# A macaron layer (FFN, Mamba2, FFN) on one core: ScalarE's order between the first FFN and the loop, and in every fourth slot of the loop

## The chip, the cores and the metric

The kernel runs on one core of a Trainium2 chip. The metric is the device time of one execution in microseconds (us), median of the runs shown. Everything is 32-bit.

## The reference, cut to what matters

```python
x = x + 0.5 * ffn(layernorm(x))        # (1, 2048, 256), inner width 688
x = x + mamba2(layernorm(x))
x = x + 0.5 * ffn(layernorm(x))

def ffn(x):                            # weights are decoded: w = lut[idx], 16 values
    return (silu(x @ gate) * (x @ up)) @ down

def mamba2(h):                         # 64 heads of 64, state 128
    gate, hbc, dt = split(h @ in_proj_w)
    x, B, C = split(silu(causal_conv4(hbc) + conv_b))
    dt = softplus(dt + dt_bias);  dA = -exp(A_log) * dt;  cum = cumsum(dA) in chunks
    y = (C B^T * exp(cum_i - cum_j) * dt) x        # inside a chunk, causal
      + exp(cum) * C state                         # state carried over chunks
      + D * x
    hid = y * silu(gate)
    return (hid * rsqrt(mean(hid^2) + eps) * norm_w) @ out_proj_w
```

## The kernel before

The engines run hand-written instruction lists of their own, joined by semaphores. There are four stages: the weights are decoded; the first FFN runs in 24 ticks; the loop computes Mamba2; the second FFN ends the kernel. The kernel uses chunks of 128 tokens and tiles of 512 (4 chunks).

**The loop.** A unit of work v is one pair of heads (128 channels) on one tile of tokens. There are 128 of them: 8 groups of 16, and in a group the tile changes every 4 units (`at_slot`). The loop index s is a *slot*; it runs from -8 to 127, and each engine does in slot s its own step of several units at once:
- TensorE, slot s: `states(s+2)`, `turn_x(s+3)`, `proj_g(s+8)`, `diag(s+1)`, `proj_x(s+8)`, `out_proj(s)`, `off(s+2)`.
- VectorE, slot s: three taps of the convolution of s+7 (L1294, written xs), between them scan steps 0 to 2 of s+2 (L1346, inner), then `skip_path(s+1)` (L1363, written hid), `times_dt` and `to_chunk_end` of s+3 (xdt, xend), scan step 3 of s+2 (L1346, written carry), `masked(s+2)` (L1322, written M: decay times CB, both in SBUF), `scale_off(s+2)` (L1354). In every fourth slot `add_out` follows (mixed).
- GpSimd, slot s: `add_squares(s)` (L1042, squares), every fourth slot `sum_halos`, then `gate(s+1)` (L1056, hid times silu of g), `split_hid(s+1)` (L1007 hid_hi, L1010 hid_lo), and in 11 slots of 16 a piece of the next group's weights (`split_x`: L1017 and L967; `split_g`; `split_wo`). In the last group there are none.
- ScalarE, slot s: `square(s)` (L825, sq), `relus(s+3)` (L848, eight instructions that write M), `evac_g(s+8)` (L830, sg), `evac_x(s+8)` (L862, xs), `exps(s+3)` (L856). evac_x(v) waits for the product (`proj_x(v)`) and, since xs has 7 buffers, for the hid of v-7.

The activation functions need tables; going from exp to silu or back is a table load. So the silus are collected: in slots divisible by 4, called **phase slots** here, ScalarE takes the silus of four g and four x (L834 and L839) at once, and the exps of that slot come after them.

**The filling of the loop.** Slots -8 to -6 (`fill`) and what `prep` adds up to slot -1 hold the rest of the first FFN's work: the root of the last layer norm's variance (L178, ln_sd), the second half of the dt branch (`dt_exp`, `dt_ln`, `dt_sum`, `cum_sums`, `copy_cum`, `to_end_arg`, `decays`, `turn_cum`) and `rows`, which takes cum and its exponential from PSUM to be stored and read back as rows.

The steps that are moved:

```python
                phase = s % GP == 0 and alive(s + 4)
                if phase:
                    for v in range(s + 4 if s < 0 else s + 5, s + 8):
                        silu_g(v)
                    for v in range(s + 4, s + 7):
                        silu_x(v)
```

Of the kernel before, what the change touches and what calls it, by code (L numbers as in the profile page):

```python
# [228 lines left out]
def macaron(nc, x, w_in, conv_w, conv_b, dt_bias, a_log, d_param, norm_w, w_out, lut, gate_idx, up_idx, down_idx, out):  # L229
# [253 lines left out]
    def alive(v):  # L483
        return 0 <= v < ALL
# [14 lines left out]
    with nc.Block() as block:  # L499
# [158 lines left out]
        def _(act):  # L658
# [73 lines left out]
            def dt_ln(b):  # L732
                act.wait_ge(ez1_ready, b + 1)
                nc.scalar.activation(DT[:, batch(b), :], ez1[:], ACT.Ln).then_inc(ln_ready, 1)
# [6 lines left out]
            def rows(b):  # L741

                for i in range(BATCH):
                    act.wait_ge(cum_turned, b * BATCH + i + 1)
                    nc.scalar.activation(zT[0:H, i, :], psum[0:H, ROW_BANKS[b][i], :], ACT.Copy).then_inc(cumT_done, 1)
                    nc.scalar.activation(eT[0:H, i, :], psum[0:H, ROW_BANKS[b][i], :], ACT.Exp).then_inc(cumT_done, 1)

            def before_hi(k):
# [40 lines left out]
            def fill(s):  # L789
                if s == -8:  # L790
                    ln2.scalar_sqrt(act, NT, (NT - 1) * CPT, NC)
                    evac_x(0)
                    evac_g(0)
                if s == -7:
                    evac_x(1)
                    ln2.scalar_hi(act, NT - 1)
                    evac_g(1)
                if s == -6:
                    evac_dt(2)
                    evac_x(2)  # L800
                    evac_dt(3)
                    evac_bc(3, (6, 7))
                    evac_g(2)

            def prep(s):
                if s == -4:
                    silu_bc(3)
                    dt_exp(1)
                if s == -3:
                    evac_B_tok(3, 6)  # L810
                if s == -2:
                    dt_ln(1)
                if s == -1:
                    decays(1)

            def square(v):
# [10 lines left out]
            def evac_g(v, how=ACT.Copy):  # L827
                act.wait_ge(g_proj, nth(v))
                act.wait_ge(hid_done, nth(v - 8))
                nc.scalar.activation(sg[:, v % 8, :], bank(G_BANK), how).then_inc(g_evac, 1)  # L830
# [27 lines left out]
            def evac_x(v):  # L858

                act.wait_ge(x_proj, nth(v))  # L860
                act.wait_ge(v_done, nth(v - 7))
                nc.scalar.activation(xs[:, v % 7, :], bank(X_BANK + v % 2), ACT.Identity,  # L862
                                     bias=conv_b_sb[:, pair_of(v):pair_of(v) + 1],
                                     scale=tap_of(v, TAPS - 1)).then_inc(x_evac, 1)
# [29 lines left out]
            for s in range(-8, ALL):  # L894
                if s < -5:
                    fill(s)
                    continue
                if s == 0:
                    rows(1)
                if alive(s):  # L900
                    square(s)
                phase = s % GP == 0 and alive(s + 4)
                if phase:
                    for v in range(s + 4 if s < 0 else s + 5, s + 8):
                        silu_g(v)
                    for v in range(s + 4, s + 7):
                        silu_x(v)
                elif alive(s + 3):
                    relus(s + 3)
                if alive(s + 8):  # L910
                    evac_g(s + 8, ACT.Silu if phase else ACT.Copy)
                    evac_x(s + 8)
                if phase:
                    silu_x(s + 7)
                    if alive(s + 3):
                        relus(s + 3)
                if alive(s + 3):
                    exps(s + 3)
                prep(s)
                if s == ALL - 3:  # L920
                    rms_sqrt(0)
# [173 lines left out]
        def _(dve):  # L1095
# [361 lines left out]
            for s in range(-8, ALL):  # L1457
                if s == -3:
                    dve.wait_ge(x1_out, 16 * NT)
                    dve.wait_ge(ln2.normed, NC)  # L1460
                    dve.wait_ge(ln2.turned, NT)
                if s == ALL - 3:
                    rms_variance(0)
                if alive(s + 7):
                    conv_tap(s + 7, 0)
                if alive(s + 2):
                    scan(s + 2, 0)
                if alive(s + 7):
                    conv_tap(s + 7, 1)
                if alive(s + 2):  # L1470
                    scan(s + 2, 1)
                if alive(s + 7):
                    conv_tap(s + 7, 2)
                if alive(s + 2):
                    scan(s + 2, 2)
                if alive(s + 1):
                    skip_path(s + 1)
                if alive(s + 3):
                    times_dt(s + 3)
                    to_chunk_end(s + 3)  # L1480
                if s == -1:
                    copy_cum(1)
                    to_end_arg(1)
                if alive(s + 2):
                    scan(s + 2, 3)
                if alive(s + 2):
                    masked(s + 2)
                    scale_off(s + 2)
                if s == ALL - 2:
                    rms_scale(0)  # L1490
                    second_residual(0)
                    third_norm(0)
                if s >= 0 and s % GP == GP - 1:
                    add_out(s)
                prep(s)
# [18 lines left out]
        def _(pe):  # L1514
# [296 lines left out]
            for s in range(-8, ALL):  # L1811
                if s < -5:
                    fill(s)
                    continue
                if alive(s + 2):
                    states(s + 2)
                if alive(s + 3):
                    turn_x(s + 3)
                if alive(s + 8):
                    proj_g(s + 8)  # L1820
                if alive(s + 1):
                    diag(s + 1)
                if s == -1:
                    pe.wait_ge(B_tok_done, NT)
                    pe.wait_ge(CB_done, NT)
                    cum_sums(1)
                    totals(1)
                if s == 0:
                    turn_cum(1)
                if alive(s + 8):  # L1830
                    proj_x(s + 8)
                if s == -5:
                    turn_z(1)
                if s == -3:
                    turn_B(3, 6)
                    make_CB(3, 7)
                if alive(s):
                    out_proj(s)
                if alive(s + 2):
                    off(s + 2)  # L1840
                if ALL - 6 <= s < ALL - 3:
                    sum_squares(s - ALL + 6)
                if s == ALL - 3:
                    turn_mixed(0)
# [44 lines left out]
```

## Time and profile before

| | us |
|---|---|
| median of 3 runs (lowest, highest) | 1329.63 (1329.51, 1329.85) |
| the profiled execution, its own time | 1329.74 |
| its span, first to last instruction | 1328.0 |
| busy TensorE, VectorE, ScalarE, GpSimd | 1281.5, 1185.5, 999.6, 891.7 |
| granted TensorE clock over the span | 0.995 of full |

Busy time is the sum over an engine's instructions. What an instruction waits for before it starts counts as idle; what slows it once it has started counts as busy. In the rows below PE is TensorE, PEld its weight loads, DVE VectorE, ACT ScalarE, POOL GpSimd, SP the engine that issues the DMAs. Times are in us from the start of the span. In a timeline row x3 means three instructions alike, merged, with the time that all of them took, and the bracket gives the idle time ahead and what ended it.

### The profile page before, as it was taken

To read this page: it belongs to the slowest core of one execution; us is meant where nothing else is said; L and a number is where in the kernel's file an instruction comes from. 1 tells how busy PE (TensorE), PEld (TensorE's weight loads), DVE (VectorE), ACT (ScalarE), POOL (GpSimd) and SP (SyncE) were. 2 spreads that over 40 slices of the span, in tenths; PEclk is the share of its full clock that TensorE was granted. 3 is DMA by queue.
4 is the path that set the end of the run, shared out by engine and by line. 5 is a ranking of instruction groups with operands and counts; after the bars stand their busy time and mean duration, and the time that the engine had idled before them with its cause. 6 is when DMAs were issued, how large, how long until landed. Compare 5 with 4: busy or idle time off the path is not lost.

```text
span 1328.0 us, 26759 instructions
## 1 busy us (share of the span) xinstructions
PE 1281.5 (96%) x8784; PEld 1080.8 (81%) x8784; DVE 1185.5 (89%) x2652; ACT 999.6 (75%) x2044; POOL 891.7 (67%) x920
## 2 busy tenths in 40 slices
PE   7999998899999999999999999999999999997998
PEld 7988886678888888887888888888878888876887
DVE  7965577899999999999999999999999999997542
ACT  1135567888888888888888888888888888883442
POOL 1033220279798988888797989888887979785332
PEclk9999999999999999999999999999999999998999
DMA  7031002365654643545655556445445654435000
GB/s 166 2 151 33 17 28 62 73 136 131 112 123 117 133 116 110 119 108 110 114 132 116 120 124 122 122 109 119 108 108 113 132 124 114 104 104 214 16 17 33
DMA packets 98105, 136.49 MB, mean 103 GB/s; under 512 B 23760, under 2 KB 45872, under 8 KB 97840
## 3 DMA queue, kind: packets, MB, share of 16 engines
q1 hardware_dynamic: 97968, 134.78, 42.7%
q8 instruction: 72, 1.18, 0.4%
q14 instruction: 65, 0.53, 0.1%
HBM read 124.78 MB, written 9.96 MB: 101 GB/s over the span
## 4 chain that ended last, share of the span: by engine, by line
PE 71%; DVE 17%; issue 7%; ACT 3%; POOL 1%; DMA 0%; DVEq 0%; POOLq 0%; SPq 0%; ACTq 0%
PE psum L38 15%; PE psum L40 13%; PE psum L39 13%; PE psum L1749 9%; PE psum L1726 7%; PE psum L1738 6%; PE psum L1527 4%; PE psum L1715 4%; DVE inner L1346 2%; DVE xs L1294 2%; DVE xdt L1304 2%; DVE xend L1312 2%; DVE mixed L1376 1%; DVE M L1322 1%; DVE carry L1346 1%
## 5 line engine op out<-in xcount | busy, mean ns | idle before, releaser
L848 ACT ACTIVATE M<-cum_row,cum_table 128x128 f32<-128x128 f32 x1024 | 312.1, 389 | 0.0
L1294 DVE SCALAR_TENSOR_TENSOR xs<-psum,conv_w_sb,xs 128x509 f32<-128x509 f32 (+2 forms) x384 | 282.2, 735 | 0.4
L1056 POOL TENSOR_TENSOR hid<-hid,sg 128x512 f32<-128x512 f32 x128 | 165.6, 1294 | 86.3 <-DVE hid L1363 86.3
L1007 POOL CAST hid_hi<-hid 128x512 fp32r<-128x512 f32 x128 | 194.0, 1516 | 8.2
L1042 POOL TENSOR_TENSOR squares<-squares,sq 128x512 f32<-128x512 f32 x124 | 161.1, 1299 | 53.3 <-ACT sq L825 53.3
L1322 DVE TENSOR_TENSOR M<-M,CB 128x1024 f32<-128x1024 f32 x128 | 187.7, 1467 | 0.0
L862 ACT ACTIVATE xs<-psum,conv_b_sb,conv_w_sb 128x512 f32<-128x512 f32 x128 | 99.1, 774 | 105.0 <-PE psum L40 66.9
L1010 POOL TENSOR_TENSOR hid_lo<-hid,hid_hi 128x512 fp32r<-128x512 f32 x128 | 166.2, 1299 | 10.2
L1749 PEld LDWEIGHTS psum<-M,xdt 128*64 128x64 f32 x2048 | 109.9, 137 | 45.9 <-issue 45.9
L1726 PE MATMUL psum<-xend,B_tok 128*128 128x128 f32 x960 | 132.0, 279 | 10.6 <-DVE carry L1346 9.8
L1749 PE MATMUL psum<-M,xdt 128*64 128x128 f32 x2048 | 140.8, 280 | 0.8 <-DVE psum L1354 0.7
L856 ACT ACTIVATE M<-M 128x1024 f32<-128x1024 f32 x128 | 134.5, 1051 | 0.5
L1726 PEld LDWEIGHTS psum<-xend,B_tok 128*128 128x128 f32 x960 | 117.6, 192 | 16.4 <-DVE xend L1312 8.3
L961 POOL TENSOR_TENSOR ffn_hidden_lo<-ffn_hidden,ffn_hidden_hi 128x512 fp32r<-128x512 f32 x24 | 31.2, 1301 | 132.6 <-ACT ffn_hidden_hi L668 132.6
L1346 DVE SCALAR_TENSOR_TENSOR inner<-inner,decay_table,psum 128x64 f32<-128x64 f32 x512 | 116.7, 267 | 0.0
L38 PE MATMUL psum<-xT_hi,gw_hi 128*128 128x512 f32 x256 | 111.7, 436 | 4.9 <-issue 4.9
L38 PE MATMUL psum<-xT_hi,xw_hi 128*128 128x512 f32 x256 | 113.4, 443 | 0.0
L1738 PE MATMUL psum<-CT,inner 128*128 128x128 f32 x768 | 107.2, 276 | 1.3 <-DVE inner L1346 0.8
L38 PE MATMUL psum<-hid_hi,wo_hi 128*128 128x512 f32 x256 | 100.9, 394 | 4.6 <-issue 3.9
L1738 PEld LDWEIGHTS psum<-CT,inner 128*128 128x128 f32 x768 | 97.6, 191 | 5.6 <-DVE inner L1346 2.1
L40 PE MATMUL psum<-xT_hi,xw_lo 128*128 128x512 f32 x256 | 101.1, 395 | 0.0
L40 PE MATMUL psum<-xT_hi,gw_lo 128*128 128x512 f32 x256 | 100.7, 393 | 0.0
(201 smaller groups left out, 3308.1 us busy)
## 6 DMA issues: line engine op xcount, KB each, us to landing
cum_row<-cum_scratch SPq DMA_DIRECT2D x256, 256.0 KB, 4.7
e_row<-e_scratch SPq DMA_DIRECT2D x256, 128.0 KB, 4.1
xw_raw<-L_attn_in_proj_w_dram SPq DMA_DIRECT2D x32, 128.0 KB, 4.8
wo_raw<-L_attn_out_proj_w_dram SPq DMA_DIRECT2D x32, 128.0 KB, 4.6
gw_raw<-L_attn_in_proj_w_dram SPq DMA_DIRECT2D x16, 256.0 KB, 5.0
x_res<-_attn_hidden_states_dram SPq DMA_DIRECT2D x4, 512.0 KB, 7.8
x_scratch<-x_res SPq DMA_DIRECT2D x4, 512.0 KB, 2.6
x_res<-x_scratch SPq DMA_DIRECT2D x1, 2048.0 KB, 10.5
```

The costliest lines, as they stand in the source:

```text
L38: nc.tensor.matmul(out, l_hi, r_hi, start=start, stop=False, skip_group_check=skip)
L39: nc.tensor.matmul(out, l_hi, r_lo, start=False, stop=False, skip_group_check=skip)
L40: return nc.tensor.matmul(out, l_lo, r_hi, start=False, stop=stop, skip_group_check=skip)
L848: last = nc.scalar.activation(M[:, v % 3, h, c * CH:(c + 1) * CH], cum_row[:, v % 2, h, c * CH:(c + 1) * CH], ACT.Relu, bias=scalar_of(CUM ...
L1007: nc.gpsimd.tensor_copy(hid_hi[:, v % 2, :], hid[:, v % 2, :]).then_inc(hid_hi_done, 1)
L1010: nc.gpsimd.tensor_tensor(hid_lo[:], hid[:, v % 2, :], hid_hi[:, v % 2, :].bitcast(F32), ALU.subtract).then_inc(hid_lo_done, 1)
L1056: nc.gpsimd.tensor_tensor(hid[:, v % 2, :], hid[:, v % 2, :], sg[:, v % 8, :], ALU.mult).then_inc(hid_done, 1)
L1294: nc.vector.scalar_tensor_tensor(xs[:, v % 7, shift:], psum[:, X_BANK + v % 2, 0:TT - shift], tap_of(v, step), xs[:, v % 7, shift:], ALU.m ...
L1322: nc.vector.tensor_tensor(M[:, v % 3], M[:, v % 3], cb, ALU.mult).then_inc(M_done, 1)
L1726: last = nc.tensor.matmul(psum[:, ST_BANK, c * P:(c + 1) * P], B_tok[:, t * CPT + c, :], xend[:, c].rearrange("p h q -> p (h q)"), start=T ...
L1738: last = nc.tensor.matmul(psum[:, Y_BANK, c * CH:(c + 1) * CH], before.rearrange("p h q -> p (h q)"), CT[:, tok:tok + CH], start=(c == fir ...
L1749: last = nc.tensor.matmul(psum[h * HP:(h + 1) * HP, Y_BANK, c * CH:(c + 1) * CH], xdt[:, v % 2, c, h, :], M[:, v % 3, h, c * CH:(c + 1) * CH],
```

## The change

Four things move, no instruction is added or removed.
- `rows` is cut in two: the copies of cum stay where they were, the exponentials (`exp_rows`) of the first half come after evac_x(0) in slot -8, those of the second half after all copies in slot 0.
- In slots up to 0 (`early`) evac_g and evac_x come ahead of relus; in slot -1 evac_x comes after exps. `dt_ln(1)` goes from the end of slot -2 to slot -3, between evac_x and relus.
- In phase slots one silu_x comes first, then evac_g. In the early ones evac_x, three silu_x and the silu_g follow; in the others the three silu_g, evac_x and the three silu_x.
- On VectorE scan step 3 comes ahead of `copy_cum` and `to_end_arg` in slot -1; on TensorE `turn_z(1)` comes ahead of proj_g in slot -5.

```diff
--- before.py
+++ after.py
@@ -743,6 +743,9 @@
                 for i in range(BATCH):
                     act.wait_ge(cum_turned, b * BATCH + i + 1)
                     nc.scalar.activation(zT[0:H, i, :], psum[0:H, ROW_BANKS[b][i], :], ACT.Copy).then_inc(cumT_done, 1)
+
+            def exp_rows(b):
+                for i in range(BATCH):
                     nc.scalar.activation(eT[0:H, i, :], psum[0:H, ROW_BANKS[b][i], :], ACT.Exp).then_inc(cumT_done, 1)
 
             def before_hi(k):
@@ -790,6 +793,7 @@
                 if s == -8:
                     ln2.scalar_sqrt(act, NT, (NT - 1) * CPT, NC)
                     evac_x(0)
+                    exp_rows(0)
                     evac_g(0)
                 if s == -7:
                     evac_x(1)
@@ -808,9 +812,8 @@
                     dt_exp(1)
                 if s == -3:
                     evac_B_tok(3, 6)
-                if s == -2:
-                    dt_ln(1)
                 if s == -1:
+                    evac_x(7)
                     decays(1)
 
             def square(v):
@@ -897,23 +900,34 @@
                     continue
                 if s == 0:
                     rows(1)
+                    exp_rows(1)
                 if alive(s):
                     square(s)
                 phase = s % GP == 0 and alive(s + 4)
+                early = s <= 0
                 if phase:
-                    for v in range(s + 4 if s < 0 else s + 5, s + 8):
-                        silu_g(v)
-                    for v in range(s + 4, s + 7):
-                        silu_x(v)
-                elif alive(s + 3):
+                    silu_x(s + 4)
+                elif alive(s + 3) and not early:
                     relus(s + 3)
                 if alive(s + 8):
                     evac_g(s + 8, ACT.Silu if phase else ACT.Copy)
+                if early and s != -1:
+                    evac_x(s + 8)
+                if s == -3:
+                    dt_ln(1)
+                if phase and not early:
+                    for v in range(s + 5, s + 8):
+                        silu_g(v)
+                if alive(s + 8) and not early:
                     evac_x(s + 8)
                 if phase:
-                    silu_x(s + 7)
-                    if alive(s + 3):
-                        relus(s + 3)
+                    for v in range(s + 5, s + 8):
+                        silu_x(v)
+                    if early:
+                        for v in range(s + 4 if s < 0 else s + 5, s + 8):
+                            silu_g(v)
+                if alive(s + 3) and (phase or early):
+                    relus(s + 3)
                 if alive(s + 3):
                     exps(s + 3)
                 prep(s)
@@ -1478,11 +1492,11 @@
                 if alive(s + 3):
                     times_dt(s + 3)
                     to_chunk_end(s + 3)
+                if alive(s + 2):
+                    scan(s + 2, 3)
                 if s == -1:
                     copy_cum(1)
                     to_end_arg(1)
-                if alive(s + 2):
-                    scan(s + 2, 3)
                 if alive(s + 2):
                     masked(s + 2)
                     scale_off(s + 2)
@@ -1816,6 +1830,8 @@
                     states(s + 2)
                 if alive(s + 3):
                     turn_x(s + 3)
+                if s == -5:
+                    turn_z(1)
                 if alive(s + 8):
                     proj_g(s + 8)
                 if alive(s + 1):
@@ -1829,8 +1845,6 @@
                     turn_cum(1)
                 if alive(s + 8):
                     proj_x(s + 8)
-                if s == -5:
-                    turn_z(1)
                 if s == -3:
                     turn_B(3, 6)
                     make_CB(3, 7)
```

ScalarE in a phase slot of the loop (slot 4), before. L834 is silu of g, L839 silu of x, L830 evac_g, L862 evac_x, L848 relus, L856 exps:

```order
L822 ACTIVATE squares<-hid 128x512
L834 ACT_TABLE_LOAD
L834 ACTIVATE sg<-sg 128x512 x3
L839 ACTIVATE xs<-xs 128x512 x3
L830 ACTIVATE sg<-psum 128x512
L862 ACTIVATE xs<-psum,conv_b_sb,conv_w_sb 128x512
L839 ACTIVATE xs<-xs 128x512
L848 ACTIVATE M<-cum_row,cum_table 128x128 x8
L856 ACT_TABLE_LOAD
L856 ACTIVATE M<-M 128x1024
L825 ACTIVATE sq<-hid 128x512
```

The same in the changed kernel (lines are 3 higher):

```order
L825 ACTIVATE squares<-hid 128x512
L842 ACT_TABLE_LOAD
L842 ACTIVATE xs<-xs 128x512
L833 ACTIVATE sg<-psum 128x512
L837 ACTIVATE sg<-sg 128x512 x3
L865 ACTIVATE xs<-psum,conv_b_sb,conv_w_sb 128x512
L842 ACTIVATE xs<-xs 128x512 x3
L851 ACTIVATE M<-cum_row,cum_table 128x128 x8
L859 ACT_TABLE_LOAD
L859 ACTIVATE M<-M 128x1024
L828 ACTIVATE sq<-hid 128x512
```

Behind evac_x there stood one silu_x, now there stand three; ahead of it six silus and evac_g, now four and evac_g.

ScalarE in slots -3 and -2, before, from relus(0) on:

```order
L848 ACTIVATE M<-cum_row,cum_table 128x128 x8
L830 ACTIVATE sg<-psum 128x512
L862 ACTIVATE xs<-psum,conv_b_sb,conv_w_sb 128x512
L856 ACTIVATE M<-M 128x1024
L716 ACTIVATE B_tok<-psum 128x512
L848 ACTIVATE M<-cum_row,cum_table 128x128 x8
L830 ACTIVATE sg<-psum 128x512
L862 ACTIVATE xs<-psum,conv_b_sb,conv_w_sb 128x512
L856 ACTIVATE M<-M 128x1024
L734 ACT_TABLE_LOAD
L734 ACTIVATE dt_table<-ez 128x512
```

In the changed kernel:

```order
L833 ACTIVATE sg<-psum 128x512
L865 ACTIVATE xs<-psum,conv_b_sb,conv_w_sb 128x512
L734 ACT_TABLE_LOAD
L734 ACTIVATE dt_table<-ez 128x512
L851 ACTIVATE M<-cum_row,cum_table 128x128 x8
L859 ACT_TABLE_LOAD
L859 ACTIVATE M<-M 128x1024
L716 ACTIVATE B_tok<-psum 128x512
L833 ACTIVATE sg<-psum 128x512
L865 ACTIVATE xs<-psum,conv_b_sb,conv_w_sb 128x512
L851 ACTIVATE M<-cum_row,cum_table 128x128 x8
L859 ACTIVATE M<-M 128x1024
```

The evacuations (L833, L865) and the logarithm (L734) stand ahead of relus(0), and exps(0) stands behind a table load.

VectorE in slot -1, before:

```order
L1304 TENSOR_TENSOR xdt<-psum,dt_table 128x512
L1312 TENSOR_TENSOR xend<-psum,to_end_table 128x512
L1213 COPY cum_table<-psum 128x512
L1218 TENSOR_TENSOR zmax<-psum,cum_table 128x512
L1346 SCALAR_TENSOR_TENSOR carry<-inner,decay_table,psum 128x64 x2
L1322 TENSOR_TENSOR M<-M,CB 128x1024
```

In the changed kernel:

```order
L1318 TENSOR_TENSOR xdt<-psum,dt_table 128x512
L1326 TENSOR_TENSOR xend<-psum,to_end_table 128x512
L1360 SCALAR_TENSOR_TENSOR carry<-inner,decay_table,psum 128x64 x2
L1227 COPY cum_table<-psum 128x512
L1232 TENSOR_TENSOR zmax<-psum,cum_table 128x512
L1336 TENSOR_TENSOR M<-M,CB 128x1024
```

The carry, which TensorE's next states waits for, is written ahead of cum_table and zmax.

## Rows read from the trace of the kernel before

**Rows 1.** The page: chain that ended last, by engine

```profile
PE 71%; DVE 17%; issue 7%; ACT 3%; POOL 1%; DMA 0%; DVEq 0%; POOLq 0%; SPq 0%; ACTq 0%
```

**Rows 2.** Stretches: PE, PEld, DVE, ACT, POOL busy (instructions), clock, DMA share, GB/s

```profile
283.93:1153.37 869.44, 862.27 (x6055) 718.05 (x6054) 867.83 (x1971) 764.67 (x1629) 740.12 (x776) 1.00 0.52 117
466.90:588.70 121.80, 120.84 (x851) 100.61 (x850) 121.56 (x276) 107.04 (x229) 104.36 (x110) 1.00 0.47 118
```

**Rows 3.** Waits from 480 to 1180: us in total, times, longest

```profile
ACT xs L862 <- DVE hid L1363: 25.6, 33, 1.2
...
PE psum L1726 <- DVE carry L1346: 5.8, 13, 0.7
```

**Rows 4.** Timeline, ScalarE, a phase slot to the next sq: start, duration

```profile
529.21 1.67 ACT L834 ACTIVATE sg<-sg 128x512 f32<-128x512 f32 x3
530.79 1.66 ACT L839 ACTIVATE xs<-xs 128x512 f32<-128x512 f32 x3
532.35 0.57 ACT L830 ACTIVATE sg<-psum 128x512 f32<-128x512 f32 x1
534.06 0.78 ACT L862 ACTIVATE xs<-psum,conv_b_sb,conv_w_sb 128x512 f32<-128x512 f32 x1 [1.13 <-DVE hid L1363]
534.74 0.62 ACT L839 ACTIVATE xs<-xs 128x512 f32<-128x512 f32 x1
535.25 2.44 ACT L848 ACTIVATE M<-cum_row,cum_table 128x128 f32<-128x128 f32 x8
...
539.97 0.62 ACT L825 ACTIVATE sq<-hid 128x512 f32<-128x512 f32 x1
```

**Rows 5.** Timeline, GpSimd, the two slots behind that phase slot

```profile
540.66 1.29 POOL L1042 TENSOR_TENSOR squares<-squares,sq 128x512 f32<-128x512 f32 x1 [2.13 <-ACT sq L825]
541.91 1.29 POOL L1056 TENSOR_TENSOR hid<-hid,sg 128x512 f32<-128x512 f32 x1
...
546.07 0.40 POOL L1017 CAST xw_hi<-xw_raw 128x256 fp32r<-128x256 f32 x1
...
547.25 1.30 POOL L1042 TENSOR_TENSOR squares<-squares,sq 128x512 f32<-128x512 f32 x1
```

**Rows 6.** Timeline, VectorE, M in the same two slots

```profile
542.68 1.59 DVE L1322 TENSOR_TENSOR M<-M,CB 128x1024 f32<-128x1024 f32 x1
...
550.28 1.21 DVE L1322 TENSOR_TENSOR M<-M,CB 128x1024 f32<-128x1024 f32 x1
```

**Rows 7.** Timeline, VectorE and GpSimd in slot 1

```profile
266.63 1.22 DVE L1322 TENSOR_TENSOR M<-M,CB 128x1024 f32<-128x1024 f32 x1
...
267.05 1.92 POOL L1042 TENSOR_TENSOR squares<-squares,sq 128x512 f32<-128x512 f32 x1 [5.76 <-ACT sq L825]
```

**Rows 8.** Timeline, all engines, slots -3 to 2: waits that move

```profile
228.75 2.43 ACT L848 ACTIVATE M<-cum_row,cum_table 128x128 f32<-128x128 f32 x8
...
232.36 0.16 DVE L1286 COPY halo<-psum 128x3 f32<-128x3 f32 x1 [0.57 <-ACT xs L862]
...
240.16 0.69 DVE L1205 TENSOR_TENSOR dt_table<-dt_table,zmax 128x512 f32<-128x512 f32 x1 [1.39 <-ACT dt_table L734]
...
248.41 1.13 PE L1726 MATMUL psum<-xend,B_tok 128*128 128x128 f32 x8 [2.00 <-DVE carry L1346]
...
251.30 1.09 PE L1749 MATMUL psum<-M,xdt 128*64 128x128 f32 x16
...
270.49 0.16 DVE L1286 COPY halo<-psum 128x3 f32<-128x3 f32 x1 [2.17 <-ACT xs L862]
```

**Rows 9.** Timeline, VectorE and GpSimd while weights are decoded

```profile
20.35 1.64 DVE L1104 TENSOR_SCALAR picked<-gate_idx_sb,lut_sb 128x1536 f32<-128x1536 int32 x1
...
19.81 1.36 POOL L953 TENSOR_TENSOR w_bc_lo<-w_bc_raw,w_bc_hi 128x512 fp32r<-128x512 f32 x1 [16.57 <-ACT w_dt_hi L877]
21.13 1.17 POOL L954 TENSOR_TENSOR w_dt_lo<-w_dt_raw,w_dt_hi 128x128 fp32r<-128x128 f32 x1
```

**Rows 10.** Timeline, GpSimd and VectorE, second slot behind the next phase slot

```profile
577.81 1.30 POOL L1042 TENSOR_TENSOR squares<-squares,sq 128x512 f32<-128x512 f32 x1
...
580.29 1.46 DVE L1322 TENSOR_TENSOR M<-M,CB 128x1024 f32<-128x1024 f32 x1
```

## The prediction

> **What bounds the kernel now.** I read the chain, then the stretches, the waits and last the timelines. The chain that ended last is 71% TensorE [rows 1]. Yet from 283.93 to 1153.37 us, which is most of the loop, TensorE is busy 862.27 of 869.44 us and VectorE 867.83 [rows 2]: two engines are full at once. The waits tell who leads. From 480 to 1180 us TensorE waits 5.8 us in 13 places, 0.7 at most, for VectorE's carry; ScalarE waits 25.6 us in 33 places for VectorE's hid [rows 3]. So ScalarE has time to spare there and VectorE has none: what delays VectorE delays the end.
>
> One wait is hidden in VectorE's own durations. In a phase slot (every fourth slot) evac_x waits 1.13 us for hid, starts at 534.06, and the next slot's sq follows at 539.97, to 540.59 [rows 4]. GpSimd's squares start right after sq, at 540.66, and gate at 541.91 [rows 5]. VectorE's M starts at 542.68, while gate runs, and lasts 1.59 us; the M of the next slot, which meets nothing, lasts 1.21 [rows 6]. The long one ends at 544.27, 1.07 behind gate's end (541.91 + 1.29 = 543.20). So M and a GpSimd operation exclude each other, the one that came later is stretched, and the stretch counts as busy time, not as a wait. The other way round, squares that started at 267.05 inside M last 1.92 us and end 1.12 behind M [rows 7].
>
> **The change part by part.**
>
> *Start-up, slots -8 to 2.* I follow whoever finishes last.
> - The root: rows(0) loses its two exponentials and their table load, which come back behind evac_x(0). VectorE would get the root earlier, but proj_g(1) waits for evac_g(0), and that now stands behind the exponentials: TensorE goes on when it did before. Net nothing.
> - turn_z(1) ahead of proj_g(3), and silu_x(0) ahead of the four silus of g: TensorE reaches turn_x(0) earlier, but in slots -4 and -3 VectorE runs taps, xdt and xend without a pause, so the next link doesn't move. Nothing.
> - Slots -3 and -2: evac_x(5) stood behind relus(0), 2.43 us from 228.75, and VectorE waited 0.57 us for it at 232.36; dt_ln(1) stood a slot later, and VectorE waited 1.39 us for it at 240.16 [rows 8]. Both waits go, 1.96 us. exps(0) comes 3 us later than before, at about 236.5, just when masked(0) wants it.
> - Slot -1: scan 3 now stands before copy_cum and to_end_arg. TensorE waited 2.00 us for its carry at 248.41 [rows 8]; that wait goes. Late next is VectorE's M(1), 2.0 us earlier than before; diag(1), until now held back by the carry to 251.30 [rows 8], follows M(1) and the scaling at about 248.4: 2.9 us earlier.
> - Slots 0 and 1: turn_cum, rows(1), square, the silus, relus(3), exps(3), sq, relus(4), evac_x(9) are the same instructions on ScalarE, back to back, in a new order; their start moves by 2.9 us. evac_x(9), for which VectorE waited 2.17 us until 270.49 [rows 8], moves with them. evac_x(8) comes 5 us earlier, but exps(3) stands behind all silus as before, so most of that is waited away at masked(3).
> - The last evacuation of slot -1 behind exps(2): needed at slot 0, a slot away. Nothing.
>
> Sum of the start-up **-2.9 us**. Its bounds: 0, if exps(0) holds masked(0) for as much as is won, and -5, if evac_x(8)'s gain is kept.
>
> *Phase slots 4 to 116, 29 of them* (120 has no evac_x). In the new order a silu_x, evac_g and three silu_g end at 529.21 + 4 x 0.52 + 0.48 = 531.8, so evac_x still waits for hid, now 2.3 us. But behind it stand three silu_x, where one stood: 2 x 0.52 = 1.04 us more before relus, exps, sq and squares [rows 4]. Whether that costs is decided at M. With hid unmoved sq ends at 541.63 and squares run from 541.71 to 543.00. M wants to start at 542.68, now inside squares and no longer inside gate. If M is let in when squares end, it ends at 543.00 + 1.08 = 544.08, **0.19 earlier** than before, and gate comes behind it.
>
> Is it let in, with gate ready and no pause between the two? One place shows it: VectorE's picked at 20.35 starts inside GpSimd's first subtraction, to 21.17, which a second follows at 21.13; picked ends at 21.99, and the second, a quarter as wide, lasts 1.17 us, to 22.30 [rows 9]. VectorE went between them. The Trainium skill (SBUF — State Buffer, "Who interferes with whom") states that whoever issues first has the shared ports for its whole instruction and the other fully blocks. By that rule M, issued 0.3 us before gate, goes first, and the trace agrees at that one place; were it the other way, the sum would be the first rival's.
>
> GpSimd pays: gate ends at 544.08 + 1.12 = 545.20, and hid_hi and hid_lo follow at full speed, 1.1 us later than before. Where GpSimd then has idle time nothing comes of it. In the second slot behind this phase it has none: with split_x (546.07 to 547.25) squares move from 547.25 to 548.37, gate starts at 549.63 [rows 5], and M, at 550.28 - 0.19 = 550.09 [rows 6], now meets it and ends at 549.63 + 1.29 + 1.08 = 552.00 instead of 551.49: **0.51 later**. Behind the next phase M starts at 580.29 + 0.3 = 580.6 and squares end at about 580.7 [rows 10]: it just makes it. The two phases behind that have no such slot; 0.19 of their gain is left. Per 16 slots -0.19 + 0.51 = +0.32, on the 121.80 us that they take now [rows 2]; seven times, less 0.3 for the last phases, which have no split: **+2.0 us**. Bounds: no gain in the loop can exceed TensorE's idle time, 869.44 - 862.27 = 7.2 us [rows 2]; no loss can exceed 29 x 1.04 = 30.2 us if each silu passes on. I take +2.0, nearer to rows 5, 6 and 9.
>
> Sum: -2.9 + 2.0 = -0.9 on the profiled execution's 1329.74, **1328.8**. The median shown, 1329.63, is 0.1 below that execution, which is nothing here.
>
> **The rivals.**
> - *Gate goes before M* (slower). If the GpSimd operation that is already queued has the ports, M ends 1.07 behind gate as before, but gate is 1.04 later, and VectorE has no idle time to make it up in: 29 x 1.04 = +30.2, less 2.9: 1357. For it: gate starts 0.04 us before squares end, without a gap [rows 5]. Against it: rows 9. It decides from the point where M starts between the starts of squares and gate, which is so in all 29 phases. 12%.
> - *The second slot behind the other phase just misses too* (slower). If M starts 0.1 us after squares end, gate holds it for 1.2 us, of which TensorE's own lateness hides 0.3: 0.9 more per 16 slots, seven times: 1335. The margin is 0.1. 14%.
> - *No penalty for the lag* (faster). GpSimd's lag is worked off or M comes before gate; each phase then gives its 0.19, of which TensorE's waits for carry let some 2 us through, and the start gives 3: 1325. 20%.
> - *The start-up gives nothing*, because exps(0) or the table loads hold VectorE as long as before: 1331.6, inside the forecast's own range.
>
> **How the numbers follow.** A measurement of this kernel can tell about 0.2%, 2.7 us, from no change: under 1327.0 is faster, over 1332.3 slower. The forecast has 54%, its own range is 1326 to 1332.5. Faster: the third rival's 20% and 8 of the forecast's. Slower: the first two rivals' 26% and 4 of the forecast's. Same: 42%. The range leaves out the first rival and the ends of the others: 1325 to 1336.
>
> **What would show it.** Start-up: no wait for dt_table, and slot 2 starts on VectorE at about 267.6 instead of 270.49. Phases: evac_x waits 2.3 us for hid; the M behind a phase ends 1.08 behind squares; gate there lasts 2.4 us instead of 1.28. 16 slots take 122.1 us. The mechanism is wrong if gate keeps its 1.28 us and that M lasts over 2; 16 slots would then take about 126. The start-up is wrong if VectorE waits for exps(0) in slot -2, or if slot 2 isn't 2 to 4 us earlier. The split's part is wrong if the M at 550.28 still lasts 1.21.

## Result, and the profile after

The change makes the kernel slower: 1354.55 us median (1353.83 to 1355.30, 4 runs) beside 1329.74 for the kernel before in the same session, a ratio of 1.0183 with a 95% interval of 1.0171 to 1.0196. That is 24.8 us where -0.9 was forecast; it lies outside the range of 1325 to 1336. The granted clock is 0.992 of full here and 0.995 before; that isn't the cause, since the new steady order alone (below) has 0.995 and loses nearly as much.

The page of the profiled execution (span 1353.6 us against 1328.0): the chain that ended last by engine, then groups (line, engine, operation, out<-in, shape, count | busy us, mean ns | idle before it). Lines of ScalarE are 3 higher than before, those of the other engines 14.

```profile
DVE 37%; issue 20%; PE 20%; ACT 13%; POOL 10%; DVEq 0%; DMA 0%; POOLq 0%; ACTq 0%; SPq 0%
...
L1336 DVE TENSOR_TENSOR M<-M,CB 128x1024 f32<-128x1024 f32 x128 | 203.3, 1589 | 2.7 <-ACT M L859 2.7
```

The same group on the page of the kernel before:

```profile
L1322 DVE TENSOR_TENSOR M<-M,CB 128x1024 f32<-128x1024 f32 x128 | 187.7, 1467 | 0.0
```

TensorE led the chain with 71% before [rows 1]; it has 20% now. Sixteen slots (states(48) to states(64)) as one stretch, with columns as in [rows 2]:

```profile
609.46:735.35 125.89, 122.66 (x851) 100.81 (x849) 124.45 (x277) 106.95 (x229) 104.34 (x110) 1.00 0.50 113
```

They take 125.89 us where they took 121.80 [rows 2], and VectorE, which had 0.24 us idle in them, now has 1.44. The waits from 480 to 1180 us (us in total, times, longest), beside [rows 3]:

```profile
ACT xs L865 <- DVE hid L1377: 77.0, 45, 2.4
...
PE psum L1740 <- DVE carry L1360: 14.4, 33, 0.7
...
DVE halo L1300 <- ACT xs L865: 8.2, 17, 0.5
```

The third row is new. VectorE's first tap of a slot waits for evac_x, 17 times, 0.48 us each. From 297 to 1225 us, with the 3 waits that fall on the tap itself where there is no halo copy, it is 24 times behind the 29 phases and 11.5 us in all; the kernel before has no such wait there. Together with the 15.6 us by which M has grown (203.3 less 187.7) that is 27.1 us; less the 1.8 us that the start-up gives (below) it is 25.3, and the spans differ by 25.6. Of M's growth 14.6 us stand in the slots 4k+2, the second behind each phase: 29 M's take 54.5 us there instead of 39.9.

**One place, from the wait to the stretch.** What follows phase slot 28. ScalarE in slot 29, sq(29) to evac_x(37):

```profile
482.41 0.61 ACT L828 ACTIVATE sq<-hid 128x512 f32<-128x512 f32 x1
482.93 2.43 ACT L851 ACTIVATE M<-cum_row,cum_table 128x128 f32<-128x128 f32 x8
485.27 0.57 ACT L833 ACTIVATE sg<-psum 128x512 f32<-128x512 f32 x1
485.74 0.77 ACT L865 ACTIVATE xs<-psum,conv_b_sb,conv_w_sb 128x512 f32<-128x512 f32 x1
```

VectorE and GpSimd in slot 30:

```profile
486.54 0.16 DVE L1300 COPY halo<-psum 128x3 f32<-128x3 f32 x1 [0.48 <-ACT xs L865]
...
490.52 1.30 POOL L1056 TENSOR_TENSOR squares<-squares,sq 128x512 f32<-128x512 f32 x1
...
491.76 1.29 POOL L1070 TENSOR_TENSOR hid<-hid,sg 128x512 f32<-128x512 f32 x1
...
491.91 2.22 DVE L1336 TENSOR_TENSOR M<-M,CB 128x1024 f32<-128x1024 f32 x1
```

From sq on, ScalarE has no pause. evac_x(37) ends at 486.51 and the tap starts at 486.54, after 0.48 us of waiting. Being late, VectorE reaches M at 491.91, 0.15 us behind the start of gate (491.76 to 493.05): M is held until gate ends and ends 1.08 behind it, 2.22 us long. In the kernel before, M of this slot starts 0.92 us behind the start of gate and lasts 1.44. So two delays meet here: VectorE is 0.48 us late, and gate, which started 0.58 us behind the end of hid, now starts 1.34 behind it. The same place in the kernel before, ScalarE and VectorE:

```profile
482.16 0.77 ACT L862 ACTIVATE xs<-psum,conv_b_sb,conv_w_sb 128x512 f32<-128x512 f32 x1
...
483.64 0.15 DVE L1286 COPY halo<-psum 128x3 f32<-128x3 f32 x1
```

There evac_x(37) ends at 482.93, 0.71 us before VectorE wants it. At the next two phases the spare time is 0.59 and 0.73 us. The change delays it by 1.04 us and brings VectorE there 0.2 us earlier.

**The place on which the prediction argued.** GpSimd and VectorE in slot 37, behind phase slot 36:

```profile
546.96 1.29 POOL L1056 TENSOR_TENSOR squares<-squares,sq 128x512 f32<-128x512 f32 x1 [3.17 <-ACT sq L828]
...
547.94 1.39 DVE L1336 TENSOR_TENSOR M<-M,CB 128x1024 f32<-128x1024 f32 x1
...
548.20 2.28 POOL L1070 TENSOR_TENSOR hid<-hid,sg 128x512 f32<-128x512 f32 x1
```

M waits inside squares, goes ahead of gate, and ends 1.08 us behind squares (548.25 to 549.33); gate ends 1.15 behind M and lasts 2.28 us. That is what the prediction said, and it is so behind 24 of the 29 phases. Behind the other five (52, 68, 84, 100 and 116) it goes the other way. GpSimd and VectorE in slot 53:

```profile
673.31 1.28 POOL L1070 TENSOR_TENSOR hid<-hid,sg 128x512 f32<-128x512 f32 x1
...
673.42 2.25 DVE L1336 TENSOR_TENSOR M<-M,CB 128x1024 f32<-128x1024 f32 x1
```

Here gate starts 0.11 us ahead of M and keeps its 1.28 us, and M is held: 2.25 us instead of the 1.61 of the kernel before. Behind these five phases VectorE doesn't wait for evac_x, which is there 0.7 us early; they are the five of 29 without the wait.

**The start-up.** VectorE in slot 2, and GpSimd's hid_hi beside its last row:

```profile
267.82 0.16 DVE L1300 COPY halo<-psum 128x3 f32<-128x3 f32 x1 [2.30 <-ACT xs L865]
...
273.42 0.61 POOL L1021 CAST hid_hi<-hid 128x512 fp32r<-128x512 f32 x1
...
273.48 1.63 DVE L1336 TENSOR_TENSOR M<-M,CB 128x1024 f32<-128x1024 f32 x1
```

Slot 2 starts at 267.82 instead of 270.49 [rows 8], 2.67 us earlier. Then hid_hi starts 0.06 us before M, and M lasts 1.63 us, 1.08 behind hid_hi's end, instead of 1.22. hid(5), written in slot 4, ends at 288.51 where it ended at 290.31: 1.8 us are left.

### The profile page after: what moved, and what is told of

It reads as the page before. It is cut to its first block, busy times and chain, and to the rows that moved or that the text cites. A ratio compares the mean times of both kernels' runs of the same rounds, so it can differ in the third digit from the quotient of the medians.

```text
span 1353.6 us, 26759 instructions
## 1 busy us (share of the span) xinstructions
PE 1295.8 (96%) x8784; PEld 1085.2 (80%) x8784; DVE 1203.5 (89%) x2652; ACT 999.8 (74%) x2044; POOL 890.3 (66%) x920
## 4 chain that ended last, share of the span: by engine, by line
DVE 37%; issue 20%; PE 20%; ACT 13%; POOL 10%; DVEq 0%; DMA 0%; POOLq 0%; ACTq 0%; SPq 0%
DVE xs L1308 9%; DVE inner L1360 7%; ACT M L851 6%; PE psum L38 4%; PE psum L40 4%; PE psum L39 4%; PE psum L1541 4%; DVE xdt L1318 3%; DVE psum L1368 3%; DVE xend L1326 3%; DVE M L1336 3%; POOL hid L1070 2%; DVE hid L1377 2%; POOL hid_hi L1021 2%; POOL hid_lo L1024 2%
## 5 line engine op out<-in xcount | busy, mean ns | idle before, releaser
L1070 POOL TENSOR_TENSOR hid<-hid,sg 128x512 f32<-128x512 f32 x128 | 189.1, 1478 | 80.9 <-DVE hid L1377 80.8
L1336 DVE TENSOR_TENSOR M<-M,CB 128x1024 f32<-128x1024 f32 x128 | 203.3, 1589 | 2.7 <-ACT M L859 2.7
L865 ACT ACTIVATE xs<-psum,conv_b_sb,conv_w_sb 128x512 f32<-128x512 f32 x128 | 99.0, 773 | 111.2 <-DVE hid L1377 99.5
L1024 POOL TENSOR_TENSOR hid_lo<-hid,hid_hi 128x512 fp32r<-128x512 f32 x128 | 172.6, 1348 | 10.4 <-PE psum L40 0.3
L1021 POOL CAST hid_hi<-hid 128x512 fp32r<-128x512 f32 x128 | 163.5, 1277 | 8.2
L39 PE MATMUL psum<-xT_lo,gw_hi 128*128 128x512 f32 x256 | 101.2, 395 | 0.0
```

The costliest lines, as they stand in the source:

```text
L1021: nc.gpsimd.tensor_copy(hid_hi[:, v % 2, :], hid[:, v % 2, :]).then_inc(hid_hi_done, 1)
L1024: nc.gpsimd.tensor_tensor(hid_lo[:], hid[:, v % 2, :], hid_hi[:, v % 2, :].bitcast(F32), ALU.subtract).then_inc(hid_lo_done, 1)
L1070: nc.gpsimd.tensor_tensor(hid[:, v % 2, :], hid[:, v % 2, :], sg[:, v % 8, :], ALU.mult).then_inc(hid_done, 1)
L1336: nc.vector.tensor_tensor(M[:, v % 3], M[:, v % 3], cb, ALU.mult).then_inc(M_done, 1)
```

## The experiments

Theory A: ScalarE's chain from hid(4k+1) through evac_x and the silus behind it to evac_x(4k+9) has become too long, VectorE waits for its end, and M meets gate because VectorE is late. Theory B: the late sq is the cause, because squares and gate come a microsecond later and VectorE meets them. The kernel before was timed beside each group of runs, at 1330.1 to 1330.9 us.

**Start-up alone, and the steady order alone.** In the one the steady phases have the old order, in the other only slots 4 and on have the new one:

```diff
+                if early:   # the change's order
...
+                else:       # the order before
```

> This is the changed kernel with the old order of ScalarE in the steady phases (slots 4 and on); only the start-up of the change is left. Both theories put the whole loss of 24.8 us (1354.55 against 1329.74) into the steady phases, since the trace of the changed kernel has hid(4) 1.8 us earlier than before: 1327.9 us. If the start-up had a share in the loss, by a shift between the engines that the loop carries on, it would be above 1332. The M behind a phase should meet gate again and end 1.07 behind it, as in [rows 6], and 16 slots should take 121.8 us.

> The kernel before with the new order in the steady phases alone. Both theories: seven times 16 slots at 125.5 us instead of 121.8 give 26 to 27 us on 1329.7, so 1356. If the loss needed the new start-up as well, it would be under 1350.

Measured: 1328.68 us, ratio 0.999 (0.998 to 0.9999), 16 slots 121.82; and 1353.08 us, ratio 1.0176 (1.016 to 1.0191), 16 slots 125.12. The loss comes with the steady order, and the start-up alone is a small gain. The two don't add: 1.0176 times 0.999 is 1.0166, and the change has 1.0183, a difference within the intervals. The traces differ too: with the steady order alone VectorE waits for evac_x behind all 29 phases (13.8 us), and 16 slots take 0.8 us less than in the change, where phase 52 and every fourth phase behind it go the other way in slot 4k+1. Why the new start-up brings that about isn't shown.

**How many silus stand behind evac_x.** In the change three; two, one and none by moving silus of x ahead of it, four by moving one of g behind it:

```diff
                     for v in range(s + 5, s + 8):
                         silu_g(v)
+                    for v in range(s + 5, s + 8 - n):
+                        silu_x(v)
                 if alive(s + 8) and not early:
                     evac_x(s + 8)
                 if phase:
-                    for v in range(s + 5, s + 8):
+                    for v in range(s + 5 if early else s + 8 - n, s + 8):
                         silu_x(v)
```

> The changed kernel, but in the steady phases all silu of x stand ahead of evac_x, none behind it (the change has three there, the kernel before one). Theory A (ScalarE's chain from hid through evac_x, the silus behind it, relus, exps, sq, relus and evac_g to evac_x(4k+9) is what VectorE's first tap of slot 4k+2 waits for): the chain is 1.56 us shorter than in the changed kernel, the wait of 0.48 us is gone, 16 slots take 121.8 us or a little less, 1326 to 1328 us. If the silus do not matter by their place but by what stands ahead of them (evac_g and the three silus of g ahead of evac_x), it stays above 1345.

> The changed kernel with one silu of x behind evac_x in the steady phases, as in the kernel before; against that, only the order of what stands ahead of evac_x differs (evac_g and the silus of g between the silus of x). Theory A: the chain behind evac_x is as long as before, so 1327 to 1329 us as with the old order in the steady phases (1328.7). If the order ahead of evac_x matters, it is above 1332.

> The changed kernel with two silu of x behind evac_x in the steady phases instead of three: ScalarE's chain is 0.52 us longer than in the kernel before, not 1.04. Theory A: the kernel before had some 0.36 us to spare at evac_x(4k+9) (1.04 less the wait of 0.48 and the 0.2 by which the first M behind a phase ends earlier), so little is left of the loss: 1330 to 1336 us. If the loss grew in proportion to the silus behind evac_x, it would be half: 1341 us.

> The changed kernel with four silus behind evac_x, one of g more: ScalarE's chain to evac_x(4k+9) is another 0.52 us longer. If each 0.52 us passes to the end, 29 times: 15 us more, 1369.6 us. Theory A with the exclusion of VectorE and GpSimd: the wait for evac_x grows from 0.48 to 1.0 us, but M of slot 4k+2, which starts 0.15 us behind the start of gate in the changed kernel and lasts 2.2 us, starts 0.67 us behind it and lasts 1.7: half or more of it is taken back, 1356 to 1362 us.

| silus behind evac_x | us | ratio to before (95%) | VectorE's waits for evac_x, us (of 29 phases) | M in all, us |
|---|---|---|---|---|
| 0 | 1325.90 | 0.9971 (0.9960 to 0.9983) | 0 | 184.1 |
| 1 | 1328.70 | 0.9989 (0.9979 to 0.9999) | 0 | 188.3 |
| 2 | 1342.15 | 1.0087 (1.0071 to 1.0102) | 5.4 (14) | 196.5 |
| 3 (the change) | 1354.55 | 1.0183 (1.0171 to 1.0196) | 11.5 (24) | 203.3 |
| 4 | 1366.50 | 1.0269 (1.0254 to 1.0285) | 23.6 (29) | 201.1 |

By the ratios, on 1330 us, the steps are 2.4, 13.0, 12.8 and 11.4 us; 29 times 0.52 us would be 15.1. So up to one silu they cost little, and from the second on four fifths of each pass to the end. The last two columns together grow by 13.6, 12.9 and 9.9 us from one silu to two, to three and to four. What stands ahead of evac_x has no part: one behind gives the same in the new order as in the old (1328.68). My two numbers from theory A, 1330 to 1336 for two and 1356 to 1362 for four, are both too low. With two behind, VectorE waits for evac_x(4k+9) behind 14 of the 29 phases. Behind the other 15 evac_x is in time (0.6 to 0.7 us to spare), and yet the slots are longer. GpSimd and VectorE in slot 49 show why:

```profile
637.81 1.28 POOL L1072 TENSOR_TENSOR hid<-hid,sg 128x512 f32<-128x512 f32 x1
...
638.34 1.83 DVE L1338 TENSOR_TENSOR M<-M,CB 128x1024 f32<-128x1024 f32 x1
```

Here gate starts 0.97 us behind hid's end (636.84) and M 1.50 behind it, so M runs into the middle of gate and lasts 1.83 us; in the kernel before gate starts 0.47 behind hid in this slot and M lasts 1.32. In these 15 phases the late sq costs VectorE 0.5 us at the first M, the way theory B says. With three, squares end so late behind 24 phases that M goes ahead of gate and this cost is gone, but the wait for evac_x has come there. With four, the wait doesn't grow everywhere as I had expected: it is 0.47 to 0.61 us behind 22 phases and 1.75 behind the other seven, while M in slot 4k+1 gets longer behind many of the 22 (1.90 instead of 1.39 behind phase 36). And gate in slot 4k+2 has moved too, which I had held fixed: in slot 46 M still starts only 0.19 us behind its start and lasts 2.16 us.

**evac_x(4k+9) ahead of evac_g(4k+9).** In slots 4k+1:

```diff
-                if alive(s + 8):
+                late_g = not early and s % GP == 1
+                if alive(s + 8) and not late_g:
                     evac_g(s + 8, ACT.Silu if phase else ACT.Copy)
...
                     evac_x(s + 8)
+                if alive(s + 8) and late_g:
+                    evac_g(s + 8)
```

> The changed kernel, but in slots 4k+1 of the steady phases evac_x(4k+9) stands ahead of evac_g(4k+9) instead of behind it: that evac_x ends 0.48 us earlier and nothing else of ScalarE moves, sq, and with it GpSimd's squares and gate, are as late as in the changed kernel. Theory A (VectorE's wait for evac_x(4k+9) is the cause, and the M that then starts 0.15 us inside gate its second half): the wait of 0.46 to 0.50 us goes, M of slot 4k+2 starts ahead of gate again, 1328 to 1334 us. Theory B (the late sq is the cause: squares and gate come 1.1 us later, and VectorE meets them whenever it comes): VectorE is early at M and is held there for longer, no more than the 29 x 0.48 = 13.9 us of the wait comes back, 1341 us or more.

Measured: 1345.95 us, ratio 1.0121 (1.0106 to 1.0136), the number of theory B. But the waits name another cause (us, times, longest):

```profile
PE psum L38 <- ACT sg L833: 15.6, 23, 1.0
```

VectorE no longer waits for evac_x and M of slot 46 lasts 1.31 us, though those of slots 38 and 42 last 1.79 and 2.33; in place of VectorE's wait TensorE waits 0.68 us for evac_g, 23 times in these 700 us, which hold 22 phases. The edit brought in a wait of its own, so the run doesn't decide between the theories. The next one was made to avoid it.

**Both evacuations ahead of relus**, in slots 4k+1:

```diff
+                first = not early and s % GP == 1 and alive(s + 8)
+                if first:
+                    evac_g(s + 8)
+                    evac_x(s + 8)
                 if alive(s + 3) and not phase and not early:
                     relus(s + 3)
```

> The changed kernel, but in slots 4k+1 of the steady phases evac_g(4k+9) and evac_x(4k+9) both stand ahead of relus(4k+4). Nothing is shortened: sq(4k+1) and sq(4k+2) are as late as in the changed kernel, and so are GpSimd's squares and gate; only the two evacuations end 2.34 us earlier, so that neither VectorE (as in the changed kernel) nor TensorE (as in the run with evac_x ahead of evac_g, where it waited 15.6 us for evac_g) waits for them. Theory A (the end of ScalarE's chain, evac_x(4k+9), is the cause, and the M that starts inside gate because of it): everything comes back, 1326 to 1330 us, 16 slots 121.5 to 121.9. Theory B (the late sq, squares and gate by themselves cost): as the run before it or worse, 1341 us or more.

Measured: 1330.97 us, ratio 1.0002 (0.9993 to 1.0011); 23.6 us of the loss are back, with sq as late as in the change. ScalarE in slot 45, then VectorE and GpSimd in slot 46:

```profile
600.53 0.61 ACT L828 ACTIVATE sq<-hid 128x512 f32<-128x512 f32 x1
601.05 0.58 ACT L833 ACTIVATE sg<-psum 128x512 f32<-128x512 f32 x1
601.53 0.77 ACT L865 ACTIVATE xs<-psum,conv_b_sb,conv_w_sb 128x512 f32<-128x512 f32 x1
...
608.64 1.30 POOL L1060 TENSOR_TENSOR squares<-squares,sq 128x512 f32<-128x512 f32 x1
...
609.47 1.56 DVE L1340 TENSOR_TENSOR M<-M,CB 128x1024 f32<-128x1024 f32 x1
...
609.89 2.28 POOL L1074 TENSOR_TENSOR hid<-hid,sg 128x512 f32<-128x512 f32 x1
```

M comes 0.42 us before gate, goes ahead of it, and gate takes the 2.28 us instead. Over the 29 slots 4k+2, M takes 44.5 us where it took 54.5 in the change and 39.9 in the kernel before. So the wait is gone with the late evac_x, and most of M's stretch with the wait: of the two theories, A carries most of the change's loss. The time is 1 us above its range and the 16 slots 0.4 above; what is left is the cost that the prediction had worked out (below). The 16 slots, the stretch from states(48) to states(64):

```profile
602.30:724.62 122.32, 120.81 (x850) 100.47 (x849) 121.65 (x277) 106.99 (x229) 105.07 (x110) 1.00 0.54 117
```

**Gate ahead of squares**, on GpSimd in slots 4k+1:

```diff
+                late = s > 4 and s % GP == 1 and alive(s)
-                if alive(s):
+                if alive(s) and not late:
                     add_squares(s)
...
                     gate(s + 1)
+                    if late:
+                        add_squares(s)
                     split_hid(s + 1)
```

> The changed kernel, but in slots 4k+1 of the steady phases GpSimd does gate(4k+2) ahead of the squares of slot 4k+1. VectorE's M there then starts inside gate, not inside squares, and ends some 0.6 us earlier. By the runs so far what counts is the chain from hid(4k+1) over ScalarE to evac_x(4k+9), which doesn't change: VectorE waits there longer by what it won (over 1 us instead of 0.48), and only what GpSimd has saved when the next gate comes can be had, none to half of the loss: 1342 to 1354 us. If the port exclusion at the first M (the step on which the prediction spent its argument) were what costs, 19 us or more would come back: under 1335 us.

Measured: 1345.31 us, ratio 1.0113 (1.0098 to 1.0128): 9.3 us by the ratios come back, within what was expected. But not as I had expected. The first M behind phase 44 starts at 607.82 inside gate and lasts 1.33 us instead of 1.96; behind 15 of the 29 phases M comes when gate is over and squares have begun, and lasts 2.18. There VectorE has no wait for evac_x; it has one behind the other 14, 13.2 us in all. From 480 to 1180 us it is 0.95 us on the mean:

```profile
DVE halo L1303 <- ACT xs L865: 10.4, 11, 1.1
```

What comes back comes in slots 4k+2: M takes 40.5 us there instead of 54.5, since gate isn't held in the slot before and squares and gate come in time. So M's stretch needed both, VectorE late by the wait and gate late behind sq and squares: it all but goes when the second is taken away with waits left, and most of it goes when the first is taken away. In that half of the loss theory B's late gate has a part.

**Can the kernel before be beaten by the same means?** Its own order with silu_x(s+7) ahead of evac_x (none behind), with the old start-up and with the new one; and the changed kernel with none behind, with squares between hid_hi and hid_lo:

```diff
                     evac_g(s + 8, ACT.Silu if phase else ACT.Copy)
+                    if phase and s >= 4:
+                        silu_x(s + 7)
                     evac_x(s + 8)
```

```diff
                 nc.gpsimd.tensor_copy(hid_hi[:, v % 2, :], hid[:, v % 2, :]).then_inc(hid_hi_done, 1)
+                if square is not None:
+                    add_squares(square)
```

> The kernel before, its start-up untouched, with silu_x(s+7) ahead of evac_x(s+8) in the steady phases, so that none stands behind. If the two gains add (1.5 to 1.8 us at the start-up; 16 slots 121.5 instead of 121.8 us, seven times 0.3), this gives 2 to 2.8 us less than the kernel before: 1327.4 to 1328.5 beside 1330.2, and lies between it and the run with both (0.9971 of it).

> The start-up of the change, the old order of ScalarE in the steady phases, and there silu_x(s+7) ahead of evac_x(s+8). The run with the old start-up had 16 slots at 121.2 us (0.9968 of the kernel before), the start-up alone gave 0.999. If they add: 0.9958, 1324.6 beside 1330.2. If the earlier start is lost again in the loop, as in the run with no silu behind evac_x (0.9971, 16 slots at 121.5), it stays at 0.997.

> The changed kernel with no silu behind evac_x in the steady phases (1325.9), and GpSimd's squares in all later slots between hid_hi and hid_lo instead of ahead of gate. Gate then starts as soon as hid is there and is over when M comes, so M keeps 1.22 us where it now takes 1.35 to 1.74. For: 16 slots at 121.5 us have some 3 us of such stretches. Against: TensorE is busy for all but 0.7 of 121.5 us, and hid_lo, for which out_proj waits, and sq, which waits for squares, come later. A gain of 0 to 5 us if GpSimd's two results are in time (1321 to 1326), 1335 or more if out_proj or sq has to wait for them.

Measured: old start-up 1326.17 us, 0.9968 (0.9955 to 0.9980); new start-up 1326.06 us, 0.9966 (0.9952 to 0.9979); squares later 1349.39 us, 1.0143 (1.0128 to 1.0158). The 16 slots with the old start-up, from states(48) to states(64):

```profile
603.00:724.16 121.16, 120.49 (x850) 100.61 (x849) 120.49 (x277) 107.12 (x229) 104.81 (x110) 1.00 0.51 117
```

They are 0.64 us shorter than before. Gate behind phase 44 starts 0.43 us behind hid instead of 0.93, since sq comes one silu earlier, and M there lasts 1.67 us instead of 2.16. Seven times 0.64 is 4.5 us, and 4.3 were measured; my 2.0 to 2.8 went by the other order's 121.5. The start-up's 1.5 us don't add to it in the medians, whose intervals of 1.7 us to either side could hide that. These two and the changed kernel with none behind are the fastest versions, 4 us under the kernel before and not told apart. With squares later, sq waits for them:

```profile
ACT sq L828 <- POOL squares L1060: 105.2, 45, 3.0
```

so that ScalarE and evac_x are late again (VectorE waits for it 29.9 us in 23 places). M is short there and nothing is won.

## Why the prediction was wrong

- **What bounds the kernel** was read rightly: VectorE has no time to spare. The next sentence, that ScalarE has time to spare, rested on its waits for hid [rows 3]. They are waits at the head of a chain which then runs without a pause to evac_x(4k+9), and the time to spare at that end was 0.6 to 0.7 us, not the 1.13 at the head.
- **The step that failed is the one on the phase slots**: "behind it stand three silu_x, where one stood: 2 x 0.52 = 1.04 us more before relus, exps, sq and squares [rows 4]. Whether that costs is decided at M." It followed the 1.04 us on ScalarE as far as sq and stopped there, because the argument had moved on to GpSimd. Behind sq stand relus, evac_g and then evac_x(4k+9); there the same 1.04 us reaches VectorE directly, and meets 0.59 to 0.73 us of spare time. The prediction had even followed this chain in the start-up, where it names evac_x(9) as what VectorE waits for [rows 8]. What the runs show in its place: VectorE waits 11.5 us for evac_x in 24 places and M takes 15.6 us more, and with both evacuations ahead of relus the wait and most of the stretch are gone, and 23.6 us come back. The bound "29 x 1.04 = 30.2 us if each silu passes on" held; 24.8 is four fifths of it.
- **The cost at M** was argued rightly for 24 of the 29 phases and sized well. There M goes ahead of gate and ends 1.08 behind squares, and gate lasts 2.25 to 2.37 us where 2.4 was forecast. In the other five gate starts 0.11 to 0.14 us ahead of M; the prediction took the order squares, M, gate to hold "in all 29 phases". With evac_x(4k+9) out of the way 16 slots take 122.32 us where 122.1 were forecast, and the kernel takes 2.3 us more than with one silu behind evac_x (1330.97 less 1328.70 in the same group of runs; 1.7 by the ratios) where +2.0 was forecast. The place is right as well: in that run M of slot 38 starts inside gate and lasts 1.92 us instead of 1.21, and counted from hid of slot 37, hid of slot 39 comes 0.51 us later than in the kernel before: the 0.51 of the prediction. TensorE shows it three slots later, from states(58) to states(59) in the next 16 slots: 8.27 us against 7.75 with the old order.
- **The rival at 1357** (gate goes before M) came within 2.5 us of the time, and that is luck. Its sign in the profile, gate at 1.28 us and M over 2 in slot 4k+1, is there behind only five of the 29 phases, and there because gate starts first, not because it was queued. Behind the other 24, M goes first. M over 2 us is found mostly one slot later. So 16 slots at 126, forecast as that rival's mark, don't tell the two apart; only the rows do.
- **The start-up** went as followed up to slot 2, forecast at about 267.6 and found at 267.82, and the wait for dt_table is gone. The -2.9 then became -1.8 (1.3 by the ratio of the start-up alone), because M of slot 2 met hid_hi and one 0.22 us wait for off came in: the prediction stopped at slot 2 and took the gain to be kept.
- **The Trainium skill's rule** (SBUF — State Buffer, "Who interferes with whom") that whoever issues first has the ports and the other blocks is borne out at each place shown here: M over gate in slot 37 and in slot 46 of the run with both evacuations ahead, gate over M in slots 30 and 53 of the change, hid_hi over M at 273.42. It was the rule to use, at a place that didn't decide.

What stays open is why about a fifth of each silu's 0.52 us doesn't pass on from the second on. The waits for evac_x and the durations of M give the size of each step to within 1.5 us, but what decides in each phase how it splits between the two, and what is left out, was not traced.

## What to carry to other kernels

When instructions are put into an in-order engine's stream, follow the delay down that stream to the first wait of the engine that bounds the kernel, for every consumer, and read the spare time there as the consumer's start less the producer's end; idle time at the head of the chain says nothing of it. Then look at what the late consumer meets: here half of the loss was a VectorE operation that, 0.5 us late, fell behind the start of a GpSimd one, itself late by the same change. Count over all repeats before calling a pattern present or absent: one place showed M ahead of gate, and in five of 29 it was the other way. And when an experiment gives a rival's number, read its waits before believing it: here it had brought in a wait of the same size.

## What the runs showed of the hardware

- The exclusion of VectorE and GpSimd has a sharp edge. Where M and a GpSimd operation overlap, M, if it starts later, ends 1.08 us behind the other; gate, if it starts later, ends 1.15 behind M: M starting 0.15 us behind gate's start takes 2.22 us, M starting 0.42 before it 1.56 (held only by squares), at 273.4 a lead of 0.06 us decided who waited, and in slot 53 one of 0.11. Behind seven phases of the change the two starts agree within 0.013 us, and M goes first.
- Between two GpSimd operations that follow without a pause, a waiting VectorE operation gets in: 547.94 to 549.33 in the change, with squares until 548.25 and gate from 548.20 to 550.48.
- Such waits don't show as waits: M's line has 2.7 us of idle time in all, for exps, and the held time isn't in it; the waits stand in its mean, 1467 ns before and 1589 after.
